# One layer of a perceiver: a 64-row tile of the array for each head in the cross-attention's main loop

## The edit

Each head of a group gets 64 rows of the array: head 0 on partitions 0 to 63, head 1 on 64 to 127. A matmul of the first pass and of the logits now contracts over 64 rows and has the 128 columns of one head; there are twice as many, on alternating row tiles. The maxima are added to the queries themselves (`max_row`: queries by the identity, plus the negated maxima) and copied to `qmax`. `kst` has three buffers, filled by two transfers a group, each writing every second partition. `vall` holds the values by key tile and head group and is read in place; `vcur` is gone. The sums are copied out of their bank by ScalarE. The queries are made in the permuted row order by matmuls; the odd units of low key parts go to GpSimd; the last nine value tiles are projected inside the first group. Loops are unrolled. In the tail the self-attention's scores are in two banks by halves; the experts' second layer holds the hidden values and moves the weights, so that its output has tokens on partitions, two experts to a bank.

```diff
-        kst = sb("kst", [P, 2, S], F16)
-        qs = sb("qs", [P, GROUPS, COLS], F16)
-        vall = sb("vall", [P, GROUPS, KT, 2 * VW])
-        vcur = sb("vcur", [P, 2, KT, 2 * VW])
+        kst = sb("kst", [P, KBUF, S], F16)          # KBUF = 3
+        qraw = sb("qraw", [P, GROUPS, COLS], F16)   # COLS = 2 * T
+        qmax = sb("qmax", [P, 2, COLS], F16)
+        vall = sb("vall", [P, KT, GROUPS, 2 * VW])
...
+        def tile(s):
+            return slice(HALFROWS * s, HALFROWS * s + HALFROWS)   # HALFROWS = 64
...
+            def stack_part(g, a, k0, k1, keys, done):
+                dst = kst[ROW0 + a:ROW0 + 2 * KROWS:2, g % KBUF, k0:k1]
+                src = keys[GD * g:GD * g + GD, a, k0:k1].unsqueeze(1).to_broadcast([GD, 2, k1 - k0])
+                sp.dma_start(dst, src).then_inc(done, 16)
...
+            for g in range(GROUPS - KBUF):
+                sp.wait_ge(ring_full, entry(g, PAIRS - 1, 1) + 1)
+                for a in range(2):
+                    stack_part(g + KBUF, a, 0, S, kparts_dram, kst_in[g % KBUF])
...
-                for i in range(2):
-                    k = CK * c + HALF * i
-                    last = pe.matmul(p1[:, h, i, 0:HALF], q, kst[:, par, k:k + HALF], start=True, stop=True)
+                for s in range(2):
+                    last = pe.matmul(p1[:, n % 2, s, 0:UK], qraw[tile(s), g, :],
+                                     kst[tile(s), g % KBUF, UK * u:UK * u + UK], start=True, stop=True)
...
-                    done = pe.matmul(dst[:, COLS * i:COLS * i + COLS],
-                                     kst[:, par, P * t:P * t + P], q, start=True, stop=True)
+            def logits(g, p, s, i):
+                t = NT * p + i
+                return pe.matmul(bank(RING_BANK[entry(g, p, s)])[:, COLS * i:COLS * i + COLS],
+                                 kst[tile(s), g % KBUF, P * t:P * t + P], qmax[tile(s), g % 2, :],
+                                 start=True, stop=True)
...
+                    for i in range(2):
+                        logits(g, p, 0, i)
+                    if g > 0 and p == CAUGHT_UP:
+                        next_values(1)
+                    entry_free(entry(g, p, 1))
+                    for s, i in ((1, 0), (0, 2), (1, 1), (0, 3)):
+                        last = logits(g, p, s, i)
+                    last.then_inc(ring_full, 1)
+                    for i in (2, 3):
+                        last = logits(g, p, 1, i)
+                    last.then_inc(ring_full, 1)
+                    waiting.append((g, p))
+                    units(UNITS_AT[kind][p])
...
+                    next_values(VALUES_AT[kind][p])
...
-                nc.vector.tensor_reduce(mx[:, par, h, c:c + 1], p1[:, h, :, 0:HALF], AX.XY,
-                                        ALU.max).then_inc(p1_empty, 1)
+                nc.vector.tensor_reduce(mx[:, g % 2, :, u], p1[:, n % 2, :, 0:UK], AX.X, ALU.max).then_inc(p1_empty, 1)
...
-                nc.vector.tensor_copy(accs[:, bass.ds(g, 1), :].rearrange("p g n -> p (g n)"),
-                                      acc[:, 0:COLS]).then_inc(acc_free, 1)
+                nc.scalar.copy(accs[:, g, :], acc[:, 0:2 * COLS]
+                               ).then_inc(acc_saved, 1)
...
-                    last = split_products(pe, bank(7 if e < E // 2 else 6)[:, T * e:T * e + T],
-                                          lambda m: w2p[:, m, k:k + D], lambda m: hs[:, b, m, T * n:T * n + T])
+                                last = pe.matmul(two_experts(b)[T * e:T * e + T, :], hs[:, b, hn, T * n:T * n + T],
+                                                 w2p[:, wn, k:k + D], start=False, stop=True, skip_group_check=True)
```

More of the change, by code:

```diff
@@ L85 @@
 N_BIAS = 6 * P
[L87 to L93, removed]
+HALFROWS = 64
+KROWS = 4 * HD
+ROW0 = 32
+MAX_ROW = (0, 96)
+PAIRS = 13
+NT = 4
+COLS = 2 * T
+RING = 3
+PROBS = 8
+KBUF = 3
+CAUGHT_UP = 2
+BIAS_AT = 4
+SUMS_AT_ROW = (1, 2, 3, 4, 5, 6)
+SUMS_AT = (11,)
+UNITS_AT = ((1, 1, 1, 1, 1, 1, 2, 1, 1, 2, 1, 1), (1,) * 12, (0,) * 12)
+VALUES_AT = ((0, 0, 0, 0, 2, 2, 1, 1, 1, 1, 1, 0), (2, 0, 1, 1, 1, 1, 1, 1, 1, 1, 1, 0), (2, 0, 1, 1, 1, 1, 1, 1, 1, 1, 1, 0))
+SPLIT1 = 4 * CK
+SECOND_AT = 5
+PER_SLOT = 2 * PAIRS + 1
+LAST_E = PER_SLOT * GROUPS - 1
+RING_BANK = []
+for e in range(LAST_E + 1):
+    RING_BANK.append(min((4, 5, 6) if e <= PER_SLOT * (GROUPS - 1) else (4, 5, 6, 2, 3),
+                         key=lambda b: max([n for n in range(e) if RING_BANK[n] == b], default=b - 8)))
+ORDER = [(x.rstrip("0123456789"), int(x.lstrip("kvmqx") or 0)) for x in (
+    "k0 k1 x k2 q0 k3 q1 k4 k5 k6 m0 k7 m1 k8 v0 m2 k9 m3 k10 v1 m4 k11 m5 k12 v2 m6 k13 m7 v3 "
+    "m8 v4 m9 v5 m10 v6 m11 v7 m12 v8 m13 v9 m14 m15").split()]
+UNITS = [x for x in ORDER if x[0] in "kv"]
+FIRST_PASS1 = sum(1 for x in ORDER[:ORDER.index(("m", 1))] if x[0] in "kv")
 UNIT_BANK = []
 for n in range(len(UNITS)):
-    UNIT_BANK.append(min((2, 3, 4, 5, 6) if n < WIDE else (4, 5, 6),
-                         key=lambda b: max([m for m in range(n) if UNIT_BANK[m] == b], default=-1)))
+    allowed = (4, 5, 6, 7) if UNITS[n][0] == "v" else (4, 5, 6, 2, 3) if n < 5 else (4, 5, 6)
+    UNIT_BANK.append(min(allowed, key=lambda b: max([m for m in range(n) if UNIT_BANK[m] == b], default=-1)))
+WARM = 8
+V_BLOCKS = 10
+LATE_V = [(40, 4), (44, 4), (48, 1)]
 IDLE = (7, 4, 6, 4, 7, 18, 2, 3)
-WARM = 9
 A_COLS = dict(x=D, ident=P, bk=1, bq=GROUPS, maskq=4, wk=D, wv=D, wq=GROUPS * STK)
@@ L335, in perceiver_layer, with entry @@
         block = ctx.enter_context(nc.Block())
[L337 to L351, removed]
+        def entry(g, p, s):
+            return PER_SLOT * g + 1 + 2 * p + s + (p == PAIRS - 1 and g < GROUPS - 1)
@@ L353, in bank, with row_entry, stacked, tiles_of @@
+        def row_entry(g):
+            return PER_SLOT * g - 2 if g else 0
+        def stacked(g):
+            return 32 * (g // KBUF + (g % KBUF == 2))
+        def tiles_of(p):
+            return range(NT * p, min(NT * p + NT, KT))
         def bank(i):
             return p1[:, i // 2, i % 2, :] if i < 4 else ring[:, i - 4, :] if i < 7 else acc[:, :]
-        po = bank(0)[:, 0:H * VW].rearrange("p (h v) -> p h v", h=H)
-        x1_ps = bank(7)[0:T, 0:D]
+        def rows(s):
+            return slice(ROW0 + KROWS * s, ROW0 + KROWS * s + KROWS)
@@ L380, in sums, with bank_read @@
+        def bank_read(engine, b, n=len(UNITS)):
+            used = [i for i in range(n) if UNIT_BANK[i] == b]
+            if used:
+                unit_read(engine, used[-1])
         def sums(pe, g):
-            pe.wait_ge(acc_free, g + 2)
+            pe.wait_ge(acc_saved, g + 1)
             for h in range(2):
                 i = 2 * g + h
-                last = pe.matmul(bank(0)[:, VW * i:VW * i + VW], accs[:, g, 2 * T * h:2 * T * h + 2 * T],
-                                 b_("sel")[:, VW * h:VW * h + VW], start=True, stop=True)
+                last = pe.matmul(po[:, i, :], accs[:, g, COLS * h:COLS * h + COLS],
+                                 b_("sel")[:, VW * h:VW * h + VW], start=False, stop=True, skip_group_check=True)
@@ L476, in tail_pe @@
                 mixture_bias(pe, bank(b), b, 0, 8 * T)
-            mixture_bias(pe, bank(7), 5, 0, E // 2 * T)
-            mixture_bias(pe, bank(6), 5, E // 2 * T, E // 2 * T, start=False)
+            for n in range(2):
+                experts_bias(pe, n)
             pe.wait_ge(xn_done, 3)
@@ L516, in tail_pe @@
             expert_out(0)
[L517 to L521, removed]
-            expert_out(2)
[L523 to L527, removed]
+            expert_out(1)
+            pe.wait_ge(gates_done, 1)
+            for e in range(2):
+                last = pe.matmul(gate2_bank[T * e:T * e + T, :], ident[0:T, 0:T],
+                                 gates[:, :].rearrange("p (n e) -> p e n", e=2)[:, e, :], start=True, stop=True)
+            last.then_inc(gate2_ps, 1)
+            expert_out(2)
+            expert_out(3)
+            pe.wait_ge(ymix_done, 4)
+            pe.matmul(y_bank, b_("ident2"), ymix[:, :], start=False, stop=True, skip_group_check=True).then_inc(y_ps, 1)
         def tail_act(act):
@@ L801, in _ @@
             nb = N_BIAS - D
-            rows, low = slice(0, 2 * BLK), slice(BLK, 2 * BLK)
+            both, low = slice(0, 2 * BLK), slice(BLK, 2 * BLK)
             pool.wait_ge(d_in_s, 16)
@@ L964, in slot @@
-            def slot(g, par):
-                for c in range(1, CHUNKS - 1):
-                    for h in range(2):
-                        chunk_max(g + 1, c + 1, h, 1 - par)
-                group_max(g + 1, 1 - par)
-                if not (isinstance(g, int) and g == GROUPS - 2):
-                    for c in range(2):
-                        for h in range(2):
-                            chunk_max(g + 2, c, h, par)
-                save_sums(g)
-            for h in range(2):
-                chunk_max(1, 1, h, 1)
@@ L978, in _, with split_queries @@
[L978 to L983 removed]
```

(177 more changed lines are left out.)

657 lines of the change are left out of this document (318 added, 339 removed).

## What the kernel has to compute

```python
x = x + xattn(layernorm(x), ctx)     # differential cross-attention
x = x + attn(layernorm(x))           # self-attention, 64 tokens, relative position bias
x = x + ffn(layernorm(x))            # 8 experts, 2 for each token

# xattn
q, k, v = query @ qw.T + qb, ctx @ kw.T + kb, ctx @ vw.T + vb
a1 = softmax(q1 k1 / 2); a2 = softmax(q2 k2 / 2)     # halves of each head
out = ((a1 - lam * a2) @ v) * 0.8                    # then the output projection
# ffn
h = relu(x @ ew1[e] + eb1[e]);  eo = h @ ew2[e] + eb2[e]
y = sum over the token's 2 experts of prob * eo
```

## Baseline

| what | before |
|---|---|
| time, median of 3 | 234.22 us (233.6 to 234.65) |
| profiled execution, span | 233.7 us |
| TensorE busy | 203.7 us, 2043 matmuls |
| VectorE busy | 154.6 us |
| ScalarE busy | 134.5 us |
| GpSimd busy | 74.9 us |
| moved by DMA | 23.02 MB |

### Profiler output for the unedited kernel

The page is one execution under the profiler, slowest core; times in us unless marked ns, Lnnn a source line. Parts: engine busy times, 40 slices in busy tenths (PEclk is TensorE's granted clock), DMA queues, the critical chain, the costliest instruction groups (busy, mean ns, idle before and its releaser), DMA issues.

```text
span 233.7 us, 5683 instructions
## 1 busy us (share of the span) xinstructions
PE 203.7 (87%) x2043; PEld 115.0 (49%) x2043; DVE 154.6 (66%) x218; ACT 134.5 (58%) x316; POOL 74.9 (32%) x61
## 2 busy tenths in 40 slices
PE   6799997548819998979999999999999999988894
PEld 1364685213304543535455555545555465655683
DVE  6869976635523886768898898898798410045273
ACT  2475454535512775666777777776776798312230
POOL 2556002079799779999800000000000000000000
PEclk9999999997995999999999999999999999999999
DMA  6957553649312643241131131131130001000000
GB/s 222 410 139 202 180 177 105 202 137 241 115 59 91 191 129 124 80 167 50 51 115 50 50 115 51 50 114 50 50 114 38 3 9 41 0 3 0 3 4 8
DMA packets 11045, 23.02 MB, mean 99 GB/s; under 512 B 2003, under 2 KB 7699, under 8 KB 11027
## 3 DMA queue, kind: packets, MB, share of 16 engines
q1 hardware_dynamic: 9506, 17.41, 22.3%
q0 software_dynamic: 1232, 4.46, 6.5%
q10 hardware_dynamic: 288, 0.92, 1.1%
HBM read 15.11 MB, written 3.25 MB: 79 GB/s over the span
## 4 chain that ended last, share of the span: by engine, by line
PE 61%; DMA 17%; DVE 8%; issue 6%; SPq 6%; ACT 2%; POOLq 0%; POOL 0%; ACTq 0%; DVEq 0%
PE acc L1060 18%; PE ring L1038 16%; DMA kst<-key_parts 15%; PE p L1021 13%; DVE mx L907 3%; SPq L725 3%; PE ring L1008 2%; DMA wa<-a_in 2%; PE p L385 2%; PE p L409 2%; PE ring L1002 1%; SPq L698 1%; DVE kparts L900 1%; ACT vall L838 1%; PE ring L409 1%
## 5 line engine op out<-in xcount | busy, mean ns | idle before, releaser
L907 DVE TENSOR_REDUCE mx<-p 128x1 f32<-128x896 f32 x112 | 117.0, 1086 | 40.1 <-PE p L1021 38.7
L859 ACT ACTIVATE probs<-ring 128x512 f32<-128x512 f32 x214 | 101.1, 547 | 51.6 <-PE ring L1038 51.5
L1021 PE MATMUL p<-kst,qs 128*128 128x448 f16 x224 | 61.6, 360 | 17.6 <-DMA kst<-key_parts 15.4
L1038 PE MATMUL ring<-qs,kst 128*128 (+1 forms) x375 | 68.0, 278 | 1.1 <-ACT qs L848 0.5
L1060 PE MATMUL acc<-probs,vcur 128*18 128x256 f32 (+1 forms) x832 | 55.1, 377 | 0.6 <-DMA vcur<-vall 0.6
L1038 PEld LDWEIGHTS ring<-qs,kst 128*128 128x128 f16 x375 | 33.2, 100 | 36.8 <-ACT probs L859 15.7
L569 POOL TENSOR_TENSOR rstd<-veps,power 64x1 f32<-64x1 f32 x3 | 1.7, 575 | 104.2 <-DVE veps L577 100.6
L1021 PEld LDWEIGHTS p<-kst,qs 128*128 (+1 forms) x224 | 20.2, 99 | 28.1 <-issue 18.3
L1060 PEld LDWEIGHTS acc<-probs,vcur 128*18 128x18 f32 x832 | 20.6, 98 | 23.0 <-ACT probs L859 10.0
L792 POOL TENSOR_SCALAR ctxT<-ctxT 128x1024 f32<-128x1024 f32 (+1 forms) x9 | 23.6, 2624 | 10.9 <-DMA ctxT<-w_in 10.4
L920 DVE COPY accs<-acc 128x256 f32 (+1 forms) x8 | 3.3, 418 | 17.6 <-PE acc L1060 17.6
(11 more groups left out here) (174 smaller groups left out, 146.0 us busy)
## 6 DMA issues: line engine op xcount, KB each, us to landing
kst<-key_parts SPq DMA_DIRECT2D x49, 112.0 KB
ctxT<-w_in POOLq DMA_DIRECT2D x8, 512.0 KB, 7.2
vcur<-vall SPq DMA_DIRECT2D x8, 441.0 KB, 10.0
key_parts<-kparts SPq DMA_DIRECT2D x7, 448.0 KB, 3.2
ctxT<-ctx_in SPq DMA_DIRECT2D x5, 448.0 KB, 7.0
ctxT<-ctx_in ACTq DMA_DIRECT2D x2, 448.0 KB, 4.7
kst<-kparts SPq DMA_DIRECT2D x14, 56.0 KB
wb<-b_in SPq DMA_DIRECT2D x1, 614.5 KB, 15.3
```

What stands on the lines that cost most here:

```text
L859: nc.scalar.activation(probs[:, k % PROBS, 0:n], src[:, 0:n], ACT.Exp, scale=SUB ** -0.5 / MSCALE).then_inc(act_done, 1)
L907: nc.vector.tensor_reduce(mx[:, par, h, c:c + 1], p1[:, h, :, 0:HALF], AX.XY, ALU.max).then_inc(p1_empty, 1)
L1021: last = pe.matmul(p1[:, h, i, 0:HALF], q, kst[:, par, k:k + HALF], start=True, stop=True)
L1038: done = pe.matmul(dst[:, COLS * i:COLS * i + COLS], kst[:, par, P * t:P * t + P], q, start=True, stop=True)
```

## On the chip

New time over old: 0.8072, so faster.

| what | after |
|---|---|
| time, median of 4 | 189.75 us (189.35 to 190.49) |
| ratio to before | 0.8072, 95% interval 0.8023 to 0.812 |
| profiled execution, span | 188.4 us |
| TensorE busy | 177.3 us, 2474 matmuls |
| VectorE busy | 144.7 us |

A forecast was written before the change was run, and what follows sets the result against it. TensorE bounded the kernel before; VectorE was to bound it after. 37 us start + 7 x 15.8 passes + 15 last pair + 3 stall + 28.5 tail = 194 us, range 184 to 211.

The forecast's parts named there:

- The row tiles: First product and logits, 61.6 and 68.0 us over eight passes, shrink by about half, 8 us a pass, if rows overlap.
- VectorE would bound the pass at 15.8 us: Steady pass over two heads: VectorE keeps 112 maxima of 1086 ns, 15.2 us a pass, and bounds at 15.8 with handoffs.
- The forecast of 12 to 14 us for TensorE: Steady pass: TensorE, busy 17.91 of 18.0 us before, falls to 12 to 14 us a pass.
- The stall would fall from 19 to 3 us: First passes, 40 to 114 us: no value copies, a third key buffer and fewer low key parts on VectorE cut it.
- The start and the tail: Projections before the first pass go from 40 to 37 us, the tail after the last from 30 to 28.5.
- last pass: The last pair of heads was put at 15 us in the sum.
- The other side: Row tiles do not overlap, logits matmuls double from 68.0 to 136 us, kernel about 270 us; slower by over 0.5%: 0.07.
- the milder case of 215 us: Row tiles do not overlap but matmuls cost half; kernel about 215 us, no chance of its own given.

## Afterwards

### Why the prediction was right in the time, and where its reasons failed

The time fell from 234.22 to 189.75 us for two main causes of about equal size. First, a pair of matmuls on two 64-row tiles runs side by side: a steady pass over two heads went from 17.81 to 14.86 us, 20.6 us over seven passes. With the changed kernel put back on full rows, everything else kept, the pass is 19.54 us and the kernel takes 219.14 us, so the row tiles are worth 29.4 us of the changed kernel. Second, the keys no longer arrive late in the first passes, which were 20.8 us longer than steady ones before and 2.8 after. With the key transfers of the old kernel alone described by rows instead of by copies, TensorE's waits for keys fell from 15.4 to 0.8 us and the kernel took 214.5 us at the fastest, against 234.08 for the old kernel beside it. What the waits leave of the 20.8 us fits the lower clock that the waiting brought: TensorE was granted 0.88 and 0.94 of full speed in the first two passes, of 33.16 and 20.56 us, which is at most 33.16 x 0.12 + 20.56 x 0.06 = 5.2 us (an estimate).

**The row tiles.** The prediction said that the first product and the logits would take half the time if rows of the array overlap as its columns do. They do: from start to start, eight logits take 0.24 us, against 0.45 on full rows, and a maximum unit (two matmuls of 448 keys, one for each head) 0.28 against 0.47. The two matmuls of a unit last 0.35 us together, as long as one alone. The Trainium skill, "TensorEngine Tiling (Array Packing)", Theoretical Speedup, gives up to 2x where a dimension, here the contraction, is at most 64. The trace shows 1.9 for the logits and 1.7 for the maximum unit, which both include the change to the next group of matmuls.

**VectorE would bound the pass at 15.8 us.** The prediction let TensorE fall to 12 to 14 us a pass and VectorE, with its maxima unchanged, set the pass. This step failed twice. VectorE does not bound: with each maximum over half the keys, its busy time fell from 14.83 to 8.95 us of a 14.86 us pass and neither the pass nor the time moved (189.67 us). TensorE bounds: with half of the value columns left out the pass went to 14.19 us and the kernel to 183.6 us. The forecast of 12 to 14 us for TensorE was too small, and it does not follow from its own rows either: 17.9 less the 8 us named is 9.9. A step over 512 keys is 0.56 us of value sums, which the change leaves alone, and 0.24 + 0.28 of the halved products, 1.08 in all; twelve steps are 13.0 us, and the remaining 1.9 us of a pass hold the last key tile, the fourteenth maximum unit, the maximum row, the product of the saved sums and a short wait for ScalarE.

And VectorE's own pace was mis-sized. The prediction took 14 times the reductions' mean of 1086 ns, 15.2 us. That length overlaps the next reduction. Where VectorE is behind, eleven take 11.06 us, 1.00 us apart, so fourteen and the small maximum behind them need about 14.2 us: the 14.19 us at which the pass stopped when TensorE was relieved. In the changed kernel VectorE looked 100% busy and had 0.7 us to spare. That 15.8 us came within 1 us of the measured pass is luck: one engine was taken too slow, the other too fast.

**The stall would fall from 19 to 3 us.** The prediction gave three reasons: no more copies of values, a third key buffer, and half of the low key parts off VectorE. The stall, the excess of the first passes over steady ones, fell from 20.8 to 2.8 us, but the main cause is not among these reasons, so the right size is luck. The old kernel with its value copies gone and all else kept took 228.3 us at best, some 6 us less; in its traced execution of 235.97 us the first passes were still 27.0, 21.1 and 20.2 us, and the first product's matmuls waited 12.2 us for keys. The third buffer and the low key parts were not measured by themselves.

The cause was how the key transfer was described: its source had the two copies as its outermost dimension. While TensorE stood still for keys from 68 to 70 us, this transfer alone moved, at 50 GB/s with a DMA share of 0.13, two engines of sixteen. With each transfer of the old kernel split so that 32 rows are outermost, the share reached 0.44 while only keys moved, and the stall went, with two buffers and the value copies still there. A pair's 784 KB took 784 / 50 = 15.7 us at the old rate, in a pass of 17.8 us, so by this estimate keys that are late once gain back only about 2 us a pass; what made the first ones late no run shows. The Trainium skill, "DMA: Bandwidth & Descriptors", Rules for kernel authors, says that a leading broadcast of c copies confines a transfer to at most c engines. The trace agrees, with 0.13 for two of sixteen. The change writes the 16 features outermost, and 392 KB land in 3.9 us. It changed the description, the buffers and the copies together; that the description alone removes the stall is shown on the old kernel. The 2.8 us left are the first pass, in which the last values are projected and VectorE catches up (17.28 us against 14.86), and 0.4 us in the second.

**The start and the tail.** Start (up to the first pass) 37 us forecast, 36.8 measured; tail 28.5 forecast, 29.1 measured; last pass 15 forecast, 15.7 measured. The sum came to 194 instead of 189.75 us because seven passes were put at 15.8 us each where the steady ones took 14.86.

**The other side.** The prediction priced row tiles that do not overlap at 270 us, with the logits' 68.0 us doubled; its own terms add up to more, 234.2 + 68.0 less 16 for the stall and 4.5 for start and tail, some 282. Either was far too high: on full rows the same number of matmuls took 219.14 us, near the milder case of 215 us that the prediction also gave.

**Open.** With the matmuls on full rows the new order has a pass of 19.54 us against 17.81 before, though it streams the same columns. By the chains of waits, 1,024 keys take 1.10 us of logits there against 0.87 before (144.19 to 146.81 us), and 1.12 us of value sums in two bursts against 0.99 in one; the first product takes 0.76 in both. Whether the smaller matmuls or the order of the steps costs this, no run told apart. Nor did a run test which edits shortened the start (3.4 us), the last pass (2.2) and the tail (1.0).

### What to carry to other kernels

When two engines both look full in a steady stage, halve the work of one and look at the stage's pitch; a busy share at 100% can be the neighbour's pace, with the instruction's shown length overlapping the next. Before blaming the order of a queue, look at the DMA share while only the suspected transfer moves: here a low, flat share during a wait came from the transfer's own description, and a broadcast dimension outermost in its source is the first thing to look for. Where a contraction fills half of the array's rows, two independent products on the two halves gave nearly half of their time back here (1.9 and 1.7 times faster), and what does not shrink (here the value sums) then weighs most.

### What the runs showed of the hardware

- A transfer whose source had two copies outermost ran on two DMA engines' worth: a share of 0.13 and 50 GB/s while nothing else moved. Split in two with 32 rows outermost, the same bytes reached a share of 0.44 and 115 GB/s while nothing else moved (140.75 to 141.75 us of that run).
- Two matmuls of 448 columns on different 64-row tiles lasted 0.35 us together, as one alone; on full rows two lasted 0.54 us.
- A burst of value sums (four matmuls on four column blocks), from its start to the start of the logits behind it, took 0.56 us with 256 columns and 0.34 with 128 (103.06 to 103.40 us in the run with half of the value columns): halving the columns saved 0.22 us, and by these two points about 0.12 us do not scale with them (an estimate).
- VectorE's maxima over 896 numbers are shown as 1.09 us each, and follow each other every 1.00 us where VectorE is behind.
- TensorE's granted clock averaged 0.88 in the first pass of the kernel before. TensorE had no matmul from 66 to 70 us, waiting for keys; from 70 us, working again, it was granted 0.50, the lower of its two levels (1.2 GHz), and from 76 us 1.00. In the passes of the changed kernel shown above it was 1.00.

```profile
66.00:68.00 2.00, 0.00 (x0) 0.00 (x0) 0.00 (x0) 0.10 (x1) 1.91 (x2) 1.00 0.13 49
68.00:70.00 2.00, 0.00 (x0) 0.00 (x0) 0.00 (x0) 0.00 (x0) 1.62 (x3) 0.76 0.13 50
70.00:72.00 2.00, 1.42 (x5) 0.74 (x6) 0.46 (x1) 0.00 (x0) 2.00 (x1) 0.50 0.56 170
72.00:74.00 2.00, 2.00 (x17) 1.10 (x19) 1.72 (x2) 1.34 (x3) 1.85 (x3) 0.50 0.13 50
...
76.00:78.00 2.00, 2.00 (x31) 1.05 (x29) 1.65 (x2) 1.51 (x4) 1.72 (x2) 1.00 0.30 75
```
